# First pair of shared half-units: from the routing to behind the tile loop

## The edit

The first pair's `up(0)`, `up(1)`, `down_pair(1)`, with `hidden_silu`, `hidden` and `combine(1)` on the other engines, go behind the tile loop, ahead of the second pair. The waits in the routing that were on the first pair's hidden values are now on the residual of the first attention (`s_a0ev`), the last earlier user of those banks, and the tile loop no longer waits for `combine(1)`.

```diff
@@ -405,7 +405,6 @@
-        NS1 = 2
         ORDER = [(0, 0), (1, 0), (2, 0), (3, 0), (0, 1), (1, 1), (2, 1), (3, 1)]
@@ -809,11 +808,9 @@   ScalarE
-            hidden_silu(0)
             act.wait_ge(s_rtT, 1)
             act.wait_ge(s_xnd, 32)
             nc.scalar.copy(lgT.rearrange("p (h t) -> p h t", h=NHALF), ps[0:E0, 6:6 + NHALF, :]).then_inc(s_lgT, 1)
-            hidden_silu(1)
             act.wait_ge(s_lsub, 1)
@@ -844,8 +841,8 @@
-            hidden_silu(2)
-            hidden_silu(3)
+            for n in range(4):
+                hidden_silu(n)
@@ -1277,8 +1274,6 @@   VectorE
-            hidden(0)
-            hidden(1)
             logits0()
@@ -1288,7 +1283,6 @@
             experts_of_tiles(last_tile)
-            combine(1)
@@ -1330,7 +1324,10 @@
+            hidden(0)
+            hidden(1)
             hidden(2)
+            combine(1)
             hidden(3)
             experts_out(0)
             combine(3)
@@ -1621,7 +1618,7 @@   TensorE, keys_values
                 elif c:
-                    pe.wait_ge(s_h, 2)
+                    pe.wait_ge(s_a0ev, C)
@@ -1716,7 +1713,7 @@   ranks
                 pe.wait_ge(s_pick, 1)
-                pe.wait_ge(s_h, 1)
+                pe.wait_ge(s_a0ev, C)
@@ -1739,8 +1736,6 @@
             norm_turn(0)
             norm_turn(1)
-            pe.wait_ge(s_xl, 2)
-            up(0)
             norm_turn(2)
             norm_turn(3)
@@ -1751,7 +1746,6 @@
             ins.then_inc(s_rtT, 1)
-            up(1)
             pe.wait_ge(s_lgT, 1)
@@ -1761,7 +1755,6 @@
             ranks()
-            down_pair(1)
             for c in range(3, C):
                 keys_out(c - 2)
                 keys_values(c)
@@ -1808,7 +1801,6 @@
             pe.wait_ge(s_texp0, 1)
-            pe.wait_ge(s_comb, combined(NS1 - 1))
@@ -1826,13 +1818,16 @@
+            up(0)
+            up(1)
             up(2)
+            pe.wait_ge(s_h0c, TILES0)
+            down_pair(1)
             up(3)
             pe.wait_ge(s_y0, TILES0)
             pe.wait_ge(s_wquant, 2)
             to_bank("wq", 0, chunk_pieces(qw[:, 0], 0, KC), ident_b, BF16)
             up(4)
-            pe.wait_ge(s_h0c, TILES0)
             down_pair(3)
```

## The program it belongs to

```python
def _L0_ffn_ref(x, w_router, we1, we3, we2, ws1, ws3, ws2):
    TOP_K = 4
    ...
    probs = jax.nn.softmax(xt @ w_router, axis=-1)       # 16 experts
    top_w, top_i = jax.lax.top_k(probs, TOP_K)
    top_w = top_w / jnp.sum(top_w, axis=-1, keepdims=True)
    ...
    g = jax.nn.silu(jnp.einsum('td,edh->teh', xt, we1)) * jnp.einsum('td,edh->teh', xt, we3)
    g = g * cw[:, :, None]
    moe_out = jnp.einsum('teh,ehd->td', g, we2)
    shared = jax.nn.silu(xt @ ws1) * (xt @ ws3) @ ws2    # 512 hidden features
    out = shared / (k + 1) + moe_out * (k / (k + 1))

x = x + jnp.tanh(g_xattn[0]) * _L0_xattn_ref(_layernorm(x), ctx_2048)
x = x + jnp.tanh(g_ffn[0]) * _L0_ffn_ref(_layernorm(x), ...)
x = x + jnp.tanh(g_xattn[1]) * _L1_xattn_ref(_layernorm(x), ctx_2048, ...)
x = x + jnp.tanh(g_ffn[1]) * _L1_ffn_ref(_layernorm(x), ...)
```

## The kernel as it stood

| what | us |
|---|---|
| median of 3 runs | 534.09 |
| lowest and highest | 528.68, 535.93 |
| the profiled execution's own time | 526.91 |
| span of its trace | 525.2 |
| TensorE busy with matmuls | 396.9 |
| VectorE busy | 296.9 |
| ScalarE busy | 187.2 |
| GpSimd busy | 173.6 |

### Profiler output for the unedited kernel

One profiled execution on the slowest core, in us unless ns is written; L12 is line 12 of the kernel. 1 busy time (PEld: TensorE's weight loads), 2 busy tenths in 40 slices (PEclk: granted clock), 3 DMA queues, 4 the chain that ended last, 5 costly groups with the idle time before them and its releaser, 6 DMA issues.

```text
span 525.2 us, 7305 instructions
## 1 busy us (share of the span) xinstructions
PE 396.9 (76%) x2252; PEld 268.2 (51%) x2252; DVE 296.9 (57%) x810; ACT 187.2 (36%) x376; POOL 173.6 (33%) x249
## 2 busy tenths in 40 slices
PE   2332699489989899852067788888988899999980
PEld 1220567368767687741034444544766465555660
DVE  3999359634555441778785577853877322222243
ACT  1762665514423332111336646455331112112110
POOL 9432543565545404775243502032005000000032
PEclk9999999879999999995556999999889999999995
DMA  7907900045544557532700030110902011111014
GB/s 231 318 33 215 293 3 2 20 119 143 143 129 120 118 114 247 162 103 71 284 36 1 6 156 1 32 32 13 308 1 94 17 40 41 57 45 40 31 51 130
DMA packets 46758, 52.54 MB, mean 100 GB/s; under 512 B 5017, under 2 KB 41633, under 8 KB 46722
## 3 DMA queue, kind: packets, MB, share of 16 engines
q1 hardware_dynamic: 42162, 39.62, 23.3%
q0 software_dynamic: 4560, 12.46, 9.8%
HBM read 38.83 MB, written 13.24 MB: 99 GB/s over the span
## 4 chain that ended last, share of the span: by engine, by line
PE 52%; DVE 27%; issue 6%; DMA 5%; POOL 5%; ACT 4%; POOLq 0%; DVEq 0%
PE ps L2048 10%; PE ps L1581 9%; PE ps L1787 8%; PE ps L1803 5%; PE ps L2067 5%; DVE mx L1380 4%; PE ps L1596 3%; PE ps L1938 3%; PE ps L1597 2%; PE ps L1598 2%; DVE X L1258 2%; DVE X L1236 1%; PE ps L1696 1%; PE ps L1712 1%; ACT XN L716 1%
## 5 line engine op out<-in xcount | busy, mean ns | idle before, releaser
L641 POOL DMA_INDIRECT x<-tokens,src_i x47 | 45.2, 963 | 41.4 <-PE ps L1581 36.2
L2048 PE MATMUL ps<-WG,xtT 128*128 x120 | 56.4, 593 | 0.5 <-ACT xtT L958 0.5
L1787 PE MATMUL ps<-W,x0T 128*128 x188 | 51.1, 396 | 1.7 <-issue 1.7
L1380 DVE TENSOR_REDUCE mx<-ps 128x4 f32<-128x1024 f32 x32 | 38.5, 1220 | 19.5 <-PE ps L1895 19.4
L694 POOL DMA_INDIRECT XN<-expert_out,slot_i x8 | 7.9, 988 | 105.5 <-DMA expert_out<-yt 103.4
L1787 PEld LDWEIGHTS ps<-W,x0T 128*128 128x128 f32 x188 | 37.1, 199 | 7.4 <-issue 2.1
L1548 DVE TENSOR_TENSOR ht<-QC,ps 128x512 f32<-128x512 f32 x15 | 10.3, 687 | 54.1 <-ACT QC L967 54.1
L922 ACT ACTIVATE PT<-ps 128x1024 f32<-128x1024 f32 x32 | 32.7, 1026 | 22.8 <-PE ps L1917 22.7
L650 POOL DMA_INDIRECT y<-expert_out,slot_i x32 | 31.5, 983 | 27.6 <-DMA expert_out<-y 18.1
L1317 DVE COPY h0T<-ps 128x128 f32<-128x128 f32 x47 | 13.7, 291 | 42.3 <-PE ps L1581 42.3
L1938 PE MATMUL ps<-PT,V 128*32 128x256 f32 x256 | 34.5, 389 | 2.4 <-DVE X L1423 1.2
(11 more groups left out here) (312 smaller groups left out, 877.6 us busy)
## 6 DMA issues: line engine op xcount, KB each, us to landing
WG<-in_L_ffn_gate_up_proj SPq DMA_DIRECT2D x8, 1024.0 KB, 7.0
W<-in_L_ffn_we SPq DMA_DIRECT2D x48, 128.0 KB, 3.2
expert_out<-y SPq DMA_DIRECT2D x47, 128.0 KB, 2.5
WD<-in_L_ffn_down_proj SPq DMA_DIRECT2D x8, 512.0 KB, 7.6
dispatched<-QXT SPq DMA_DIRECT2D x1, 1920.0 KB, 7.7
xt<-dispatched SPq DMA_DIRECT2D x15, 128.0 KB, 2.2
expert_out<-yt SPq DMA_DIRECT2D x15, 128.0 KB, 1.7
CX<-in_ctx SPq DMA_DIRECT2D x1, 1024.0 KB, 5.6
```

Source lines behind the costliest of these rows:

```text
L641: nc.gpsimd.indirect_dma_start(out=x0[i % XBUF][:], out_offset=None, in_=xn_d.ap(), in_offset=bass.IndirectOffsetOnAxis(ap=src0_i[:, i:i + ...
L1380: nc.vector.tensor_reduce(mx[:, c2, 4 * q:4 * q + 4].rearrange("p (i two) -> p two i", two=2), ps[:, bank:bank + 2, :].rearrange("p a (i m ...
L1787: ins = nc.tensor.matmul(ps[:, i % 2, 0:2 * P], x0T[i % 2][:, k, :], W0[:, e, k, :], start=(k == 0), stop=(k == KC - 1))
L2048: ins = nc.tensor.matmul(ps[:, 2 * (i % 2) + half, :], xtT[i % 2][:, k, :], WG[:, e, k, half * I1:(half + 1) * I1], start=(k == 0), stop=( ...
```

## Forecast, written ahead of the run

TensorE was taken to bound the routing; behind the tile loop, gathered rows, VectorE's combines and TensorE in turn. About 6.8 us lost behind less 3.4 gained in front: about 3 us slower, 536.5 us, range 530 to 543.

## Timing with the edit

Run time went up by 0.77%.

| | before | after |
|---|---|---|
| median of 20 runs, us | 531.43 | 535.74 |
| lowest and highest, us | 526.95, 536.68 | 530.54, 538.69 |
| the profiled execution's own time, us | 526.91 | 538.52 |
| span of its trace, us | 525.2 | 536.7 |

The ratio of after to before is 1.0077, 95% interval 1.0044 to 1.011: about 4.1 us slower (0.0077 x 531.43), between 2.3 and 5.8 us. That is less than the 11.5 us between the two spans: the traced execution of after was among the slowest of its kernel and that of before among the fastest, and 6 of the 11.5 us lie behind 257 us, in code that did not change, so the stages are compared by their marks and not by the spans.

A forecast was written before the change was run, and what follows sets the result against it.

The forecast's parts named there:

- the loss of 6.8 us behind the tile loop: Behind the tile loop: 9.0 us more TensorE work, about 2.2 us absorbed, about 6.8 us reaching the next block's first norm.
- the gain of 3.4 us in front of it: In the routing, ahead of the tile loop: removing `down_pair(1)`, 3.56 us on TensorE's path, gains about 3.4 us.
- `up(0)` fills a wait [...], and `up(1)` mostly fills the wait for the copied logits, so I count nothing for them.: In the routing: `up(0)` fills a wait for normalised tokens, `up(1)` mostly one for copied logits; removing them counted as nothing.
- the way to a much worse end: Key and value products: without `up(0)` and `up(1)` TensorE's clock may stay low, 0.43 instead of 0.23 us, 12.8 us more, 550 us.
- The limit by VectorE: In the routing: VectorE, building the gather's masks, done near 95 us, close to where the keys' last transposes would then start.

## Afterwards

### Why the prediction was right in its time, and wrong in front of the loop

The time, 535.74 us, is where the forecast put it (536.5 us, range 530 to 543, about 3 us slower than before; measured 4.1 us slower, 2.3 to 5.8). Of its two terms, the loss of 6.8 us behind the tile loop held, and the gain of 3.4 us in front of it did not come. That the time still fell so near is partly luck: from the traces' two stages alone 7 us would follow, and part of what makes it 4.1 is not accounted for.

**The main cause of the slower time: the moved pair is 8.85 us of TensorE work in a stretch where TensorE had almost no idle time.** The forecast was 9.0 us added, 2.2 us absorbed, 6.8 us reaching the first norm of the next block. Measured from the loop's end to that norm: 8.85 us more busy, 1.80 us absorbed, 30.55 us grown to 37.60, which is 7.05 us. The 1.80 us are TensorE's wait ahead of `up(6)`, for which the forecast had 2.2: TensorE worked until 215.87 us there and not until 215.4. TensorE makes the half-units there without a gap, so the path left the gathered rows and VectorE and went over to TensorE. Sixteen of the pair's 24 up matmuls left out there (the correction products, so that two half-units are less exact), with VectorE's work kept, brought the stretch down from 37.60 to 34.67 us and the ratio to the kernel before from 1.0077 (1.0044 to 1.011) to 1.0024 (0.9991 to 1.0058). With the down product alone moved behind the loop, 3.45 us of TensorE work, the stretch grew by 1.46 us.

**The step that failed: "`up(0)` fills a wait [...], and `up(1)` mostly fills the wait for the copied logits, so I count nothing for them."** As work, `up(0)` was rightly counted as nothing: the router's products, which make the logits, began at 64.10 us without it, before at 64.07. But the two kept TensorE at the upper level of its clock. Without them TensorE worked in short pieces between waits of 5.1, 1.5 and 1.1 us. It made the router's products at 0.43 us each until 68.53 us, and from 71.97 to 77.69 us, while busy without a gap, it had a granted clock of 0.50, 1.2 GHz. The rank matmuls ended at 81.39 us and not at 78.60. So the removal of `down_pair(1)`, 3.56 us, which was to give 3.4 us in front, gave nothing: the first gather started at 100.69 us, before at 100.59. With 24 unread matmuls put back in the two old places, the pair itself staying behind the loop, the granted clock in those 5.7 us was 1.00 and the gather started at 98.55 us; the ratio was 1.0042 (1.0015 to 1.0068).

The Trainium skill ("TensorE: Matmul & The Clock Gate", the part "Wait — 56ns, not 53.3ns?") gives 426.7 ns from start to start for matmuls of 512 columns on a cold array and 215.7 ns on a warm one; the trace agrees at the lower level (0.43 us) and has 0.23 us at the upper. What set off the fall at 71.97 us stays open. The same page of the Trainium skill, in "HAM oscillation — how this bites in real kernels", tells of a kernel whose bursts of matmuls are shorter than the waits between them and which falls back to the slow clock again and again. The trace is not quite that case: only its first wait, 5.1 us, was longer than the burst behind it (2.0 us), and the waits of 1.5 and 1.1 us, on either side of a burst of 4.9 us, came closer to the fall.

**The clock was named, but only as the way to a much worse end.** The forecast had it stay low through all the key and value products, 12.8 us and 550 us in all. It was low in the router's products, and then for 5.7 us, in half of the first and all of the second of the eight turns of the keys and values. That delayed the rank matmuls by 2.8 us, and it was enough to cancel the gain, because VectorE's chain of 17.9 us from the rank matmuls to the end of its masks hangs on them.

**`up(1)` did not mostly fill its wait.** Before the change the logits were copied by 68.06 us, but TensorE took them up at 69.81, when `up(1)` was done: about 1.7 of its 3.0 us stood on TensorE's path. With the clock held and `up(1)` gone these might have been gained too; no run shows it.

**The limit by VectorE was placed too early.** It was estimated done near 95 us; before the change its masks ended at 96.30 us. So with the clock held and the two up steps in their place, the gain in front is about 2.7 us and not 3.4. This is what was measured with the two up steps left in the routing and only the down product moved: the gather started at 97.85 us, 2.74 us earlier.

**What the sum leaves open.** Nothing gained in front and 7.05 us lost behind make 7.05 us; measured are 4.1 us (2.3 to 5.8). In the two traces 1.33 us less are in the tile loop, whose work the change does not touch (92.08 us from its first product to its end before, 90.75 after). Over five traced executions of kernels with the same loop it was between 90.75 and 94.03 us, so single traces differ here by more than what is missing. Another 0.3 us come back between the two norms of the next block (21.71 us before, 21.41 after). At the second of these norms the kernel after is 5.41 us behind (257.44 against 252.03 us), inside the interval of the measured time. Whether the remaining 1.3 us are more than noise is open.

### What to carry to other kernels

Work that fills an engine's waits is not free to take out: on TensorE it can be, as here, what holds the clock up for the work behind it, so ask what the next matmuls will cost at the lower level, and which other engine's chain starts from them. And before work moves to another stage, take that stage's idle time of the engine from the trace, and what each wait is for: here 3.2 us of idle time took up 1.8 of 8.85 us, because the other 1.4 us waited for what the work itself brings. When a removed piece frees one engine's path, look for the chain that ends next; here it was VectorE's, less than 3 us behind.

### What the runs showed of the hardware that was not expected

- TensorE's clock fell while the engine was busy. After the change it rose at about 68.5 us, stood at 0.97 from 70.09 to 71.97 us, and was then at 0.50 for 5.7 us in which matmuls followed each other without a gap; the waits just before had been only 1.5 and 1.1 us. In the kernel with the 24 unread matmuls put back, it stayed up (1.00) over a wait of 1.65 us ahead of the router's products.
- The granted clock of the windows does not show everything: in the kernel before it reads 1.00 from 56.88 to 60.24 us, where matmuls of 512 columns start 0.43 us apart, the step of the lower level. The steps themselves tell the level there.
